# Layer 1 of a CIN tower on unsplit products: one full-precision matmul per tile in place of three passes

## The chip, the cores and the metric

One core of one Trainium2 chip runs the kernel. The metric is the device time of one execution in microseconds (us); lower is better.

## The reference

For 1024 samples, 39 fields are looked up in 39 tables (16 numbers each). With x0 the 39 x 16 matrix of a sample, three layers follow, each of 128 outputs:

```
xk = x0                                   # b f d
for W in (f0, f1, f2):
    z = einsum('bfd,bgd->bfgd', x0, xk).reshape(b, f * g, d)
    xk = einsum('bpd,pm->bmd', z, W)      # outs.append(xk)
result = sum over d of the three outs, concatenated
h = relu([result, dense_ctx] @ W_top1 + b_top1)
h = relu(h @ W_top2 + b_top2);  y = h @ W_top3
```

All is float32.

## The kernel before

The samples go through in 8 chunks (`c`) of 128, a chunk in 4 groups (`g`) of 32 samples, which are 512 columns (sample, number). A group is 4 units (`u`) of 128 columns, and a unit 10 blocks (`b`) of up to 4 fields. So a group has 40 blocks (`k`) and a chunk 160; where the text says block 104, it counts within the chunk. Chunk 0 and the last two are written out, chunks 1 to 5 run in a loop of the program (`chunks`, L257).

Layer 1 of a group is 7 tiles (`t`). Rows of x0, shifted against each other, are multiplied: `pair_b[:, t]` times `pair_a` gives `prod`, 117 x 512. TensorE sums the 7 tiles in the bank `p_x1`. To keep float32 accuracy with the shorter operand type fp32r, every operand is split into a high and a low part, and a tile is three passes: high x high, low weight x high, high weight x low (`layer1`, L854 to L865). VectorE multiplies (`form`, L452, L463), ScalarE rounds to the high part (`high`, L575, L582), VectorE subtracts to get the low part (`low`, L465, L472). Layer 1 is always computed for the next group, in the midst of the present one.

Layer 2 is the bulk: each block is three such passes (L884, L885, L887) into one of 5 banks `p_y`. ScalarE empties blocks 0, 3, 5, 7 of a unit, scaled by x0 (`scale_block`, L604), VectorE the other six, scaled and summed (`sum_block`, L512). POOL adds the parts of a unit (`join`, L386 to L403). Layer 3 contracts with x0 (`contract`, L768; `layer3`, L782), and the top layers follow (L793 to L815); these are plain float32 matmuls, put among the layer-2 blocks of later groups and of the next chunk.

x0 of the next chunk is gathered by POOL (L376, indirect DMA), transposed by TensorE (L742, after blocks 86, 92, 98 and 104), evacuated by ScalarE (L547), stored twice to memory (L563), and read back by SP as `pair_a` and `pair_b` (L319, L333). Behind four of these loads SP's queue holds the load of the ids of the next chunk but one (L302), and POOL waits for those ids inside `join` of unit 10, before its last add.

Every engine runs its own program in order and waits on semaphores. What stands where is set by tables of block numbers:

```
L1_PROD, L1_HIGH, L1_LOW, L1_MULTIPLY = ([4 * t + at for t in range(T1)] for at in (0, 2, 3, 9))
X1_HIGH, X1_LOW = 34, 35
```

So tile t is multiplied after VectorE's block 4t, rounded after ScalarE's block 4t + 2, subtracted after block 4t + 3, and its matmuls follow TensorE's block 4t + 9; `x1_out` and `x1_in` hand the finished layer 1 on after blocks 34 and 35. `prod`, `prod_high` and `prod_low` have two places each.

Of the kernel before, what the change touches and what calls it, by code (L numbers as in the profile page):

```python
# [28 lines left out]
def build_cin_tower(nc, dense_ctx, ids, tables, W_top1, b_top1, W_top2, b_top2, W_top3, f0, f1, f2, out):  # L29
# [58 lines left out]
    L1_PROD, L1_HIGH, L1_LOW, L1_MULTIPLY = ([4 * t + at for t in range(T1)] for at in (0, 2, 3, 9))  # L88
# [25 lines left out]
    with ExitStack() as ctx:  # L114
# [9 lines left out]
        w1_high = sb("w1_high", [R1, T1, M], fp32r)  # L124
        w1_low = sb("w1_low", [R1, T1, M], fp32r)
# [19 lines left out]
        prod = sb("prod", [R1, 2, N])  # L145
        prod_high = sb("prod_high", [R1, 2, N], fp32r)
        prod_low = sb("prod_low", [R1, 2, N], fp32r)
# [43 lines left out]
        high_ready = sem("high_ready")  # L191
        low_ready = sem("low_ready")
# [233 lines left out]
        def _(dve):  # L426
# [20 lines left out]
            for n, (low, whole, high) in enumerate(((w1_low, f0_sb, w1_high), (w2_low, f1_sb, w2_high))):  # L447

                dve.wait_ge(weights_high, n + 1)
                dve.tensor_tensor(low[:], whole, high[:].bitcast(fp32), ALU.subtract).then_inc(weights_split, 1)  # L450

            def form(c, g, t):  # L452
# [9 lines left out]
                wait(dve, low_ready, n - 1)  # L462
                dve.tensor_tensor(prod[:, place(n, 2), :], pair_b[:, t, :], pair_a[:], ALU.mult).then_inc(prod_ready, 1)  # L463

            def low(c, g, t):  # L465

                n = T1 * group(c, g) + t

                dve.wait_ge(high_ready, value(n + 1))

                wait(dve, prod_used, n - 1)
                dve.tensor_tensor(prod_low[:, place(n, 2), :], prod[:, place(n, 2), :],  # L472
                                  prod_high[:, place(n, 2), :].bitcast(fp32), ALU.subtract).then_inc(low_ready, 1)
# [44 lines left out]
            for t in range(T1):  # L518
                form(0, 0, t)
                if t:  # L520
                    low(0, 0, t - 1)
            low(0, 0, T1 - 1)
            x1_in(0, 0)

            def body(c):
                for g in range(GRP):
                    for k in range(GB):
# [4 lines left out]
                        if not is_last(c, g):  # L532
                            if k in L1_PROD:
                                form(*after(c, g), L1_PROD.index(k))
                            if k in L1_LOW:
                                low(*after(c, g), L1_LOW.index(k))
# [6 lines left out]
        def _(act):  # L543
# [30 lines left out]

            def high(c, g, t):  # L575

                n = T1 * group(c, g) + t

                act.wait_ge(prod_ready, value(n + 1))

                wait(act, prod_used, n - 1)
                act.activation(prod_high[:, place(n, 2), :], prod[:, place(n, 2), :], ACT.Copy).then_inc(high_ready, 1)  # L582
# [365 lines left out]
```

## Time and profile before

| | |
|---|---|
| median of 3 runs | 1538.77 us (1536.1 to 1541.17) |
| span of the profiled execution, first to last instruction | 1541.0 us |
| granted TensorE clock, mean | 0.980 |
| TensorE matmul / weight load busy | 1404.6 / 1115.1 us |
| VectorE / ScalarE / POOL busy | 1190.1 / 872.7 / 1043.7 us |

Of the profiled execution the span is what is shown; no whole time stands beside it, and the three runs lie from 4.9 us below it to 0.2 us above. Busy time of TensorE counts a matmul until its modelled end, which overlaps the next one, so steps from start to start say more than durations.

### The profile page before, as it was taken

The page shows a single profiled execution, that of the slowest core. Times are in us where ns is not written, and L with a number is a line of the kernel's source. Part 1 is how long each engine was busy: PE and PEld are TensorE (multiplying, and loading weights), DVE is VectorE, ACT ScalarE, POOL GpSimd, SP SyncE. Part 2 cuts the span into 40 slices and gives each one's busy share as a digit, 9 for nine tenths or more (in the row PEclk, how much of TensorE's full clock was granted, in tenths as well). Part 3 has the DMA queues.
Part 4 walks back from the last instruction along what each step waited for, and adds up shares of the span by engine and source line. Part 5 has one row for each costly group of instructions (what it writes and reads, how often), then busy time and mean ns, then how long its engine had stood idle before and what let it go on. Part 6 is the DMA issues. An engine that isn't in the chain of part 4 may idle for free.

```text
span 1541.0 us, 26196 instructions
## 1 busy us (share of the span) xinstructions
PE 1404.6 (91%) x6072; PEld 1115.1 (72%) x6072; DVE 1190.1 (77%) x3473; ACT 872.7 (57%) x2805; POOL 1043.7 (68%) x958
## 2 busy tenths in 40 slices
PE   0199999999899988999899998999989999999998
PEld 0067777887678766887768876788767877788776
DVE  1089989679895889858897798967989589977980
ACT  1056756457563666546665475645856367745770
POOL 7658868766786748856588666876578675644560
PEclk9999999999999999999999999999999999999999
DMA  9421131111211121111221103111121112110000
GB/s 260 92 76 53 27 94 49 39 47 47 59 48 32 47 74 49 54 28 28 75 55 47 28 27 94 49 41 47 38 63 49 34 46 74 51 44 29 23 1 0
DMA packets 39903, 81.55 MB, mean 53 GB/s; under 512 B 10502, under 2 KB 19056, under 8 KB 39658
## 3 DMA queue, kind: packets, MB, share of 16 engines
q1 hardware_dynamic: 26824, 71.99, 14.9%
q0 software_dynamic: 9984, 2.58, 2.2%
q10 hardware_dynamic: 2928, 5.12, 1.4%
q8 instruction: 61, 1.00, 0.3%
q14 instruction: 106, 0.87, 0.2%
HBM read 74.54 MB, written 8.23 MB: 54 GB/s over the span
## 4 chain that ended last, share of the span: by engine, by line
PE 61%; DVE 9%; POOL 8%; issue 7%; DMA 6%; ACT 6%; SPq 2%; DVEq 0%; ACTq 0%; POOLq 0%
PE p_y L884 13%; PE p_y L887 12%; PE p_y L885 12%; PE p_top L782 10%; DVE sum_y L512 6%; POOL emb L376 4%; DMA ids_sb<-in_ids 3%; ACT scaled_y L604 3%; PE p_cross L768 3%; PE p_x L862 2%; PE p_x L863 2%; PE p_x L864 2%; DVE prod L463 2%; ACT x_diag L613 2%; DMA x_twice<-x0T 2%
## 5 line engine op out<-in xcount | busy, mean ns | idle before, releaser
L604 ACT ACTIVATE scaled_y<-p_y,x0R 128x128 f32<-128x128 f32 x2048 | 582.8, 374 | 383.2 <-PE p_y L887 313.1
L512 DVE SCALAR_TENSOR_TENSOR sum_y<-p_y,x0R,sum_y 128x128 f32<-128x128 f32 x2432 | 672.4, 340 | 114.6 <-PE p_y L887 113.5
L884 PE MATMUL p_y<-w_high,x_high 128*128 128x512 f32 (+1 forms) x1280 | 569.7, 445 | 52.8 <-ACT scaled_y L604 28.3
L887 PE MATMUL p_y<-w_high,x_low 128*128 128x512 f32 (+1 forms) x1280 | 506.4, 396 | 1.9 <-DMA emb<-in_tbl,ids_sb 1.9
L885 PE MATMUL p_y<-w_low,x_high 128*128 128x512 f32 (+1 forms) x1280 | 506.2, 395 | 0.0
L376 POOL DMA_INDIRECT emb<-in_tbl,ids_sb x312 | 317.5, 1017 | 95.0 <-issue 68.2
L884 PEld LDWEIGHTS p_y<-w_high,x_high 128*128 128x128 f32 x1280 | 247.3, 193 | 146.1 <-DVE sum_y L512 42.2
L887 PEld LDWEIGHTS p_y<-w_high,x_low 128*128 128x128 f32 x1280 | 245.6, 192 | 54.8 <-DMA emb<-in_tbl,ids_sb 2.3
L885 PEld LDWEIGHTS p_y<-w_low,x_high 128*128 128x128 f32 x1280 | 248.4, 194 | 50.1 <-issue 0.4
L386 POOL TENSOR_TENSOR scaled_y<-scaled_y 128x512 f32<-128x512 f32 x128 | 167.1, 1305 | 138.6 <-ACT scaled_y L604 137.3
L582 ACT ACTIVATE prod_high<-prod 117x512 fp32r<-117x512 f32 x224 | 143.5, 641 | 189.9 <-DVE prod L463 184.1
L394 POOL TENSOR_TENSOR scaled_y<-scaled_y,sum_y 128x512 f32<-128x512 f32 x128 | 198.2, 1549 | 68.1 <-DVE sum_y L512 61.6
L463 DVE TENSOR_TENSOR prod<-pair_b,pair_a 117x512 f32<-117x512 f32 x224 | 193.8, 865 | 61.8 <-DMA pair_b<-x_twice 34.7
L390 POOL TENSOR_TENSOR scaled_y<-scaled_y 128x512 f32<-128x512 f32 x128 | 182.1, 1422 | 76.3 <-ACT scaled_y L604 67.5
L512 DVE SCALAR_TENSOR_TENSOR sum_y<-p_y,x0R,scaled_y 128x128 f32<-128x128 f32 x512 | 143.5, 342 | 97.1 <-PE p_y L887 51.0
L472 DVE TENSOR_TENSOR prod_low<-prod,prod_high 117x512 fp32r<-117x512 f32 x224 | 198.4, 886 | 4.0 <-ACT prod_high L582 3.9
L782 PE MATMUL p_top<-cross,w 128*128 128x128 f32 x624 | 168.1, 432 | 0.5 <-ACT cross L622 0.5
L782 PEld LDWEIGHTS p_top<-cross,w 128*128 128x128 f32 x624 | 129.6, 209 | 25.2 <-ACT cross L622 1.0
L396 POOL TENSOR_TENSOR scaled_y<-scaled_y 128x256 f32<-128x256 f32 x128 | 111.0, 867 | 10.0
L403 POOL TENSOR_TENSOR x2T<-scaled_y 128x128 f32<-128x128 f32 x128 | 67.2, 525 | 72.6 <-DMA ids_sb<-in_ids 61.4
L862 PE MATMUL p_x<-prod_high,w_high 117*128 117x512 f32 x224 | 91.3, 408 | 14.7 <-DVE prod_low L472 14.5
L768 PE MATMUL p_cross<-x_diag,x2T 128*128 128x320 f32 x256 | 92.8, 444 | 5.6 <-POOL scaled_y L390 1.9
(58 smaller groups left out, 852.3 us busy)
## 6 DMA issues: line engine op xcount, KB each, us to landing
pair_b<-x_twice SPq DMA_DIRECT2D x64, 702.0 KB
pair_a<-x_twice SPq DMA_DIRECT2D x32, 234.0 KB
pair_b<-x_twice SPq DMA_DIRECT2D x32, 234.0 KB
emb<-in_tbl,ids_sb POOLq DMA_INDIRECT x312, 2.5
x_twice<-x0T ACTq DMA_DIRECT2D x32, 156.0 KB
f_fg<-in_L_rec_f SPq DMA_DIRECT2D x2, 760.5 KB
f_gf<-in_L_rec_f SPq DMA_DIRECT2D x2, 760.5 KB
wt<-in_W_top SPq DMA_DIRECT2D x1, 768.0 KB, 17.1
```

The costliest lines, as they stand in the source:

```text
L376: pool.indirect_dma_start(emb[:, f, :], None, tables[f], bass.IndirectOffsetOnAxis(ap=ids_sb[:, f:f + 1], axis=0)).then_inc(gathered, 16)
L386: pool.tensor_tensor(blocks[:, 1], blocks[:, 1], blocks[:, 2], ALU.add).then_inc(joined, 1)
L390: pool.tensor_tensor(blocks[:, 1], blocks[:, 1], blocks[:, 3], ALU.add).then_inc(joined, 1)
L394: pool.tensor_tensor(blocks[:, 1], blocks[:, 1], sum_y[:, u % 2], ALU.add).then_inc(joined, 1)
L463: dve.tensor_tensor(prod[:, place(n, 2), :], pair_b[:, t, :], pair_a[:], ALU.mult).then_inc(prod_ready, 1)
L472: dve.tensor_tensor(prod_low[:, place(n, 2), :], prod[:, place(n, 2), :], prod_high[:, place(n, 2), :].bitcast(fp32), ALU.subtract).then_i ...
L512: dve.scalar_tensor_tensor(sum_y[:, u % 2, i, :], p_y[k % YBANKS][:, i * P:(i + 1) * P], x0R[:, UG * g + u, f:f + 1], scaled_y[:, u % 2, 0 ...
L604: last = act.activation(scaled_y[:, u % 2, a, i, :], p_y[k % YBANKS][:, i * P:(i + 1) * P], ACT.Copy, scale=x0R[:, UG * g + u, BF * b + i: ...
L782: last = pe.matmul(p_top[:, 0:P], w3[:, f, :], cross[:, :, f], start=(f == 0), stop=(f == F - 1))
L884: pe.matmul(bank, x1_high[:, g % 2, columns], high, start=True, stop=False)
L885: pe.matmul(bank, x1_high[:, g % 2, columns], low, start=False, stop=False)
L887: pe.matmul(bank, x1_low[:, g % 2, columns], high, start=False, stop=True).then_inc(y_ready, 1)
```

## The change

The products are no longer split. One float32 matmul per tile takes `prod` and `w1` as they are. `high`, `low`, their buffers, semaphores and weights go; `prod` gets four places; the matmul of a tile follows block 4t + 5 instead of 4t + 9 and waits for `prod_ready`.

```diff
-    L1_PROD, L1_HIGH, L1_LOW, L1_MULTIPLY = ([4 * t + at for t in range(T1)] for at in (0, 2, 3, 9))
+    PRODS = 4
+    L1_PROD, L1_MULTIPLY = ([4 * t + at for t in range(T1)] for at in (0, 5))
...
-        w1_high = sb("w1_high", [R1, T1, M], fp32r)
-        w1_low = sb("w1_low", [R1, T1, M], fp32r)
+        w1 = sb("w1", [R1, T1, M])
...
-        prod = sb("prod", [R1, 2, N])
-        prod_high = sb("prod_high", [R1, 2, N], fp32r)
-        prod_low = sb("prod_low", [R1, 2, N], fp32r)
+        prod = sb("prod", [R1, PRODS, N])
...
-                wait(dve, low_ready, n - 1)
-                dve.tensor_tensor(prod[:, place(n, 2), :], pair_b[:, t, :], pair_a[:], ALU.mult).then_inc(prod_ready, 1)
-
-            def low(c, g, t):
-
-                n = T1 * group(c, g) + t
-
-                dve.wait_ge(high_ready, value(n + 1))
-
-                wait(dve, prod_used, n - 1)
-                dve.tensor_tensor(prod_low[:, place(n, 2), :], prod[:, place(n, 2), :],
-                                  prod_high[:, place(n, 2), :].bitcast(fp32), ALU.subtract).then_inc(low_ready, 1)
+                wait(dve, prod_used, n - PRODS + 1)
+                dve.tensor_tensor(prod[:, place(n, PRODS), :], pair_b[:, t, :], pair_a[:],
+                                  ALU.mult).then_inc(prod_ready, 1)
...
-            def high(c, g, t):
-
-                n = T1 * group(c, g) + t
-
-                act.wait_ge(prod_ready, value(n + 1))
-
-                wait(act, prod_used, n - 1)
-                act.activation(prod_high[:, place(n, 2), :], prod[:, place(n, 2), :], ACT.Copy).then_inc(high_ready, 1)
...
-            act.activation(w1_high[:], f0_sb, ACT.Copy).then_inc(weights_high, 1)
+            act.activation(w1[:], f0_sb, ACT.Copy).then_inc(weights_high, 1)
...
-                at = place(n, 2)
                 if t == 0:
 
                     wait(pe, parts_ready, group(c, g))
 
-                pe.wait_ge(low_ready, value(n + 1))
-                pe.matmul(p_x1[:], w1_high[:, t, :], prod_high[:, at, :], start=(t == 0), stop=False)
-                pe.matmul(p_x1[:], w1_low[:, t, :], prod_high[:, at, :], start=False, stop=False)
-                pe.matmul(p_x1[:], w1_high[:, t, :], prod_low[:, at, :], start=False,
+                pe.wait_ge(prod_ready, value(n + 1))
+                pe.matmul(p_x1[:], w1[:, t, :], prod[:, place(n, PRODS), :], start=(t == 0),
                           stop=(t == T1 - 1)).then_inc(prod_used, 1)
```

Three queues show the new order. First TensorE, in group 0 of chunk 0, from block 7 of the group to the first tile of the next group's layer 1; before:

```order
L884 MATMUL p_y_2<-w2_high,x1_high 128x512
L885 MATMUL p_y_2<-w2_low,x1_high 128x512
L887 MATMUL p_y_2<-w2_high,x1_low 128x512
L884 MATMUL p_y_3<-w2_high,x1_high 128x512
L885 MATMUL p_y_3<-w2_low,x1_high 128x512
L887 MATMUL p_y_3<-w2_high,x1_low 128x512
L884 MATMUL p_y_4<-w2_high,x1_high 128x384
L885 MATMUL p_y_4<-w2_low,x1_high 128x384
L887 MATMUL p_y_4<-w2_high,x1_low 128x384
L862 MATMUL p_x1<-prod_high,w1_high 128x512
L863 MATMUL p_x1<-prod_high,w1_low 128x512
L864 MATMUL p_x1<-prod_low,w1_high 128x512
```

and now, from block 4 of that group:

```order
L848 MATMUL p_y_4<-w2_high,x1_high 128x512
L849 MATMUL p_y_4<-w2_low,x1_high 128x512
L851 MATMUL p_y_4<-w2_high,x1_low 128x512
L848 MATMUL p_y_0<-w2_high,x1_high 128x512
L849 MATMUL p_y_0<-w2_low,x1_high 128x512
L851 MATMUL p_y_0<-w2_high,x1_low 128x512
L828 MATMUL p_x1<-prod,w1 128x512
L848 MATMUL p_y_1<-w2_high,x1_high 128x512
```

The first tile has moved from behind block 9 to behind block 5, and three matmuls have become one. Second, VectorE's queue from the start of the same group; before:

```order
L463 TENSOR_TENSOR prod<-pair_b,pair_a 117x512 [waits low_ready,pair_b_in_0,pair_a_in]
L512 SCALAR_TENSOR_TENSOR sum_y<-p_y,x0R,scaled_y 128x128 [waits tr_evac,scaled,y_ready]
L512 SCALAR_TENSOR_TENSOR sum_y<-p_y,x0R,scaled_y 128x128 x3
L512 SCALAR_TENSOR_TENSOR sum_y<-p_y,x0R,sum_y 128x128 [waits summed,y_ready]
L512 SCALAR_TENSOR_TENSOR sum_y<-p_y,x0R,sum_y 128x128 [waits summed] x3
L472 TENSOR_TENSOR prod_low<-prod,prod_high 117x512 [waits prod_used,high_ready]
L512 SCALAR_TENSOR_TENSOR sum_y<-p_y,x0R,sum_y 128x128 [waits summed,y_ready]
L512 SCALAR_TENSOR_TENSOR sum_y<-p_y,x0R,sum_y 128x128 [waits summed] x3
L463 TENSOR_TENSOR prod<-pair_b,pair_a 117x512 [waits low_ready,pair_b_in_1]
```

and now:

```order
L457 TENSOR_TENSOR prod<-pair_b,pair_a 117x512 [waits prod_used,pair_b_in_0,pair_a_in]
L497 SCALAR_TENSOR_TENSOR sum_y<-p_y,x0R,scaled_y 128x128 [waits tr_evac,scaled,y_ready]
L497 SCALAR_TENSOR_TENSOR sum_y<-p_y,x0R,scaled_y 128x128 x3
L497 SCALAR_TENSOR_TENSOR sum_y<-p_y,x0R,sum_y 128x128 [waits summed,y_ready]
L497 SCALAR_TENSOR_TENSOR sum_y<-p_y,x0R,sum_y 128x128 [waits summed] x3
L497 SCALAR_TENSOR_TENSOR sum_y<-p_y,x0R,sum_y 128x128 [waits summed,y_ready]
L497 SCALAR_TENSOR_TENSOR sum_y<-p_y,x0R,sum_y 128x128 [waits summed] x3
L457 TENSOR_TENSOR prod<-pair_b,pair_a 117x512 [waits prod_used,pair_b_in_1]
```

The multiplications stand where they stood, and the subtraction between them is gone. Third, ScalarE's queue in group 2 of chunk 0, around the evacuation of the last x0 transposes (L547, now L527) and the first store (L563, now L543); before:

```order
L613 ACTIVATE x0_diag<-x0R,own_sample 128x4x40
L582 ACTIVATE prod_high<-prod 117x512 [waits prod_used,prod_ready]
L613 ACTIVATE x0_diag<-x0R,own_sample 128x4x40 x2
L604 ACTIVATE scaled_y<-p_y_3,x0R 128x128 [waits y_ready]
L604 ACTIVATE scaled_y<-p_y_3,x0R 128x128 x3
L613 ACTIVATE x0_diag<-x0R,own_sample 128x4x40 x2
L604 ACTIVATE scaled_y<-p_y_0,x0R 128x128 [waits y_ready]
L604 ACTIVATE scaled_y<-p_y_0,x0R 128x128 x3
L547 ACTIVATE x0T<-p_top 39x4x16x8 [waits tr_ready]
L613 ACTIVATE x0_diag<-x0R,own_sample 128x4x40 x2
L582 ACTIVATE prod_high<-prod 117x512 [waits prod_used,prod_ready]
L563 DMA x0_twice<-x0T 39x2x512 [waits tr_evac]
```

and now:

```order
L584 ACTIVATE x0_diag<-x0R,own_sample 128x4x40 x3
L575 ACTIVATE scaled_y<-p_y_3,x0R 128x128 [waits y_ready]
L575 ACTIVATE scaled_y<-p_y_3,x0R 128x128 x3
L584 ACTIVATE x0_diag<-x0R,own_sample 128x4x40 x2
L575 ACTIVATE scaled_y<-p_y_0,x0R 128x128 [waits y_ready]
L575 ACTIVATE scaled_y<-p_y_0,x0R 128x128 x3
L527 ACTIVATE x0T<-p_top 39x4x16x8 [waits tr_ready]
L584 ACTIVATE x0_diag<-x0R,own_sample 128x4x40 x2
L543 DMA x0_twice<-x0T 39x2x512 [waits tr_evac]
```

The copies into `prod_high` have left the queue, and the rest keeps its order.

## Rows read from the trace of the kernel before

**Rows 1.** The page, part 1: busy time, share of the span, instructions of each engine.

```profile
PE 1404.6 (91%) x6072; PEld 1115.1 (72%) x6072; DVE 1190.1 (77%) x3473; ACT 872.7 (57%) x2805; POOL 1043.7 (68%) x958
```

**Rows 2.** Windows of chunk 3, groups 0 to 3: length, busy PE, PEld, DVE, ACT, POOL, clock.

```profile
615.50:666.32 50.82, 50.82 (x214) 41.57 (x214) 36.60 (x107) 26.49 (x85) 41.71 (x38) 0.97 0.16 42
666.32:714.85 48.53, 48.53 (x225) 39.53 (x225) 36.11 (x105) 25.55 (x84) 32.31 (x31) 1.00 0.16 43
714.85:751.82 36.97, 36.50 (x167) 29.30 (x166) 35.79 (x108) 29.95 (x97) 21.15 (x19) 1.00 0.15 42
751.82:798.74 46.92, 38.73 (x159) 29.73 (x158) 39.93 (x116) 26.12 (x86) 35.11 (x32) 0.93 0.23 68
```

**Rows 3.** Timeline of TensorE, chunk 1, one tile of layer 1: start, length, instruction.

```profile
402.78 0.40 PE L862 MATMUL p_x<-prod_high,w_high 117*128 117x512 f32 x1
403.02 0.39 PE L863 MATMUL p_x<-prod_high,w_low 117*128 117x512 f32 x1
...
403.48 0.43 PE L884 MATMUL p_y<-w_high,x_high 128*128 128x512 f32 x1
```

**Rows 4.** Timeline of TensorE, chunk 3, after block 124; in brackets idle time before, releaser.

```profile
760.83 0.79 PE L884 MATMUL p_y<-w_high,x_high 128*128 128x512 f32 x1 [4.82 <-ACT scaled_y L604]
```

**Rows 5.** Timelines of ACT, PE, SP and POOL, chunk 3, from block 102 on.

```profile
738.58 0.64 ACT L582 ACTIVATE prod_high<-prod 117x512 fp32r<-117x512 f32 x1
...
739.14 0.60 PE L742 MATMUL p_top<-ident,emb 128*39 128x128 f32 x4
...
740.05 0.40 PE L887 MATMUL p_y<-w_high,x_low 128*128 128x512 f32 x1
...
742.39 0.60 ACT L547 ACTIVATE x0T<-p_top 39x512 f32<-39x512 f32 x1
...
750.97 0.38 SPq L302 DMA_DIRECT2D ids_sb<-in_ids  x1
...
759.15 0.45 POOL L403 TENSOR_TENSOR x2T<-scaled_y 128x128 f32<-128x128 f32 x1 [10.19 <-DMA ids_sb<-in_ids]
```

**Rows 6.** Window of the same place, behind the wait.

```profile
760.80:766.50 5.70, 5.67 (x13) 4.33 (x14) 5.60 (x14) 2.89 (x10) 4.94 (x5) 0.51 0.05 6
```

**Rows 7.** Timelines of VectorE and TensorE, chunk 3, group 3, around block 148.

```profile
783.84 1.95 DVE L472 TENSOR_TENSOR prod_low<-prod,prod_high 117x512 fp32r<-117x512 f32 x1
...
786.88 0.44 PE L884 MATMUL p_y<-w_high,x_high 128*128 128x384 f32 x1 [1.22 <-DVE sum_y L512]
```

**Rows 8.** Timeline of TensorE, the jump from chunk 3 to chunk 4.

```profile
798.74 0.49 PE L884 MATMUL p_y<-w_high,x_high 128*128 128x512 f32 x1 [2.03 <-issue]
```

**Rows 9.** The chain that ended last, chunk 3, one contraction: start, time on the chain.

```profile
624.16 0.54 PE p_cross L768 x2
```

**Rows 10.** Timeline of TensorE, chunk 0, block 86.

```profile
171.32 0.50 PE L887 MATMUL p_y<-w_high,x_low 128*128 128x512 f32 x1 [1.91 <-DMA emb<-in_tbl,ids_sb]
```

**Rows 11.** Groups by line and form (busy us, mean ns); line L463's durations.

```profile
L472 DVE TENSOR_TENSOR prod_low<-prod,prod_high 117x512 fp32r<-117x512 f32 x224 | 198.4, 886 | 4.0 <-ACT prod_high L582 3.9
...
L582 ACT ACTIVATE prod_high<-prod 117x512 fp32r<-117x512 f32 x224 | 143.5, 641 | 189.9 <-DVE prod L463 184.1 <-PE p_x L864 5.6
...
L463 DVE TENSOR_TENSOR prod<-pair_b,pair_a x224: 670/724/1793, 70.8 to 1462.1; 117x512 f32<-117x512 f32 x112
```

**Rows 12.** Waits over the whole span: us in total, times, longest us.

```profile
PEld p_y L884 <- DVE sum_y L512: 42.2, 82, 1.7
...
PE p_y L884 <- DVE sum_y L512: 13.5, 19, 1.2
```

**Rows 13.** Timelines of VectorE and TensorE at the start, layer 1 of the first group.

```profile
76.16 0.69 DVE L463 TENSOR_TENSOR prod<-pair_b,pair_a 117x512 f32<-117x512 f32 x1 [4.67 <-DMA pair_b<-x_twice]
...
87.62 0.63 PE L863 MATMUL p_x<-prod_high,w_low 117*128 117x512 f32 x1
88.05 0.63 PE L864 MATMUL p_x<-prod_low,w_high 117*128 117x512 f32 x1
```

**Rows 14.** Timeline of TensorE, chunk 0, after block 124.

```profile
211.17 0.80 PE L884 MATMUL p_y<-w_high,x_high 128*128 128x512 f32 x1 [3.14 <-ACT scaled_y L604]
```

More of the change, by code:

```diff
@@ L190, in build_cin_tower @@
         prod_ready = sem("prod_ready")
-        high_ready = sem("high_ready")
-        low_ready = sem("low_ready")
         prod_used = sem("prod_used")
@@ L445, in _ @@
             dve.wait_ge(setup_done, 6)
-            for n, (low, whole, high) in enumerate(((w1_low, f0_sb, w1_high), (w2_low, f1_sb, w2_high))):
-                dve.wait_ge(weights_high, n + 1)
-                dve.tensor_tensor(low[:], whole, high[:].bitcast(fp32), ALU.subtract).then_inc(weights_split, 1)
+            dve.wait_ge(weights_high, 2)
+            dve.tensor_tensor(w2_low[:], f1_sb, w2_high[:].bitcast(fp32), ALU.subtract).then_inc(weights_split, 1)
             def form(c, g, t):
@@ L519, in _ @@
                 form(0, 0, t)
-                if t:
-                    low(0, 0, t - 1)
-            low(0, 0, T1 - 1)
             x1_in(0, 0)
@@ L534, in body @@
                                 form(*after(c, g), L1_PROD.index(k))
-                            if k in L1_LOW:
-                                low(*after(c, g), L1_LOW.index(k))
                             if k == X1_LOW:
@@ L690, in _ @@
             x0R_batch(0, 0)
-            for t in range(T1):
-                high(0, 0, t)
             x1_out(0, 0)
-            act.wait_ge(weights_split, 2)
+            act.wait_ge(weights_split, 1)
             def body(c):
@@ L703, in body @@
                         if not is_last(c, g):
-                            if k in L1_HIGH:
-                                high(*after(c, g), L1_HIGH.index(k))
                             if k == X1_HIGH:
@@ L903, in _ @@
             x0R_batch(0, 0)
-            pe.wait_ge(weights_split, 2)
+            pe.wait_ge(weights_high, 1)
+            pe.wait_ge(weights_split, 1)
             for t in range(T1):
```

## The prediction, made before the changed kernel was run

> **What bounds the kernel now.** I read the page first: TensorE is busy 91% of the span, VectorE 77%, POOL 68% [rows 1]. A busy share alone doesn't say who ends the wait, so I then split one chunk of the steady loop (chunk 3, 183.24 us) into its four groups [rows 2]. In groups 0 and 1 TensorE is busy for the whole stretch (50.82 of 50.82 us, 48.53 of 48.53); in group 2 for 36.50 of 36.97. Only group 3 leaves it idle, 8.2 of 46.92 us. VectorE is close behind in group 2 alone (35.79 us). Since a busy row of this profile also counts a matmul's tail, I checked the starts: the passes of layers 1 and 2 begin 0.23 to 0.24 us apart with nothing between [rows 3]. So TensorE really is the bound in three groups of four.
>
> Group 3 has three holes. Block 124 is followed by 4.82 us without matmul [rows 4], because POOL stands 10.19 us before its last add of unit 10, waiting for the ids of the next chunk but one [rows 5]. The granted clock, 1.00 in group 2, is 0.51 in the 5.7 us behind the wait [rows 2, 6], the lower of its two levels, 1.2 instead of 2.4 GHz. Later TensorE waits 1.22 us for a bank that VectorE hadn't emptied, while one `prod_low` took 1.95 us [rows 7]. At the loop's jump 2.03 us pass that no semaphore explains [rows 8].
>
> **The change part by part.**
>
> *TensorE, the cost.* A tile of layer 1 now takes 0.70 us (402.78 to 403.48, three passes of 512 columns) [rows 3]. The new one is a plain fp32 product with contiguous operands. The kernel already has one of these: the contraction of 320 columns, two instructions, holds TensorE 0.54 us [rows 9]. For 512 columns that is 0.54 x 512/320 = 0.864 us. So a tile costs 0.164 us more, not less, although three matmuls become one in the code. There are 224 tiles (32 groups of 7): if each showed, 224 x 0.164 = 36.7 us.
>
> Full-precision products are four passes by the Trainium skill ("FP8 and Floating Point Precision", TensorE Precision Notes). Four passes at 0.233 us would be 0.93 us a tile. The row gives 3.7 of those passes; the row decides, and the rule's price is a rival below.
>
> *Which tiles show.* The tile moves from block 9 + 4t of a group to block 5 + 4t. What TensorE does between the x0 transposes of block 104 and block 124 ends in the ids wait, whose length is fixed by the transfers; a tile there is free. That holds 3 tiles before (blocks 105, 109, 113), 2 after (105, 109), in six chunks (0 to 5; the last two fetch no ids). In chunk 0 TensorE also waits at block 86 for the gathered rows of chunk 1 (1.91 us) [rows 10], which POOL issues at its own pace: ahead of it lie 14 tiles before, 15 after (block 85 joins them). Of the 217 tiles of the loop there show 217 - 14 - 18 = 185 before, 129.5 us, and 217 - 15 - 12 = 190 after, 164.2 us. **Cost: +34.7 us.**
>
> *VectorE, the relief.* 224 subtractions go, 198.4 us busy [rows 11], 6.2 us a group. The path gets of this only what TensorE waits for VectorE: 13.5 us in the whole run once matmuls have drained, 42.2 us counted from the weight loads [rows 12]. So the gain lies between 0 and 42.2; I take 11, since it is nearest to the 13.5 (the larger figure counts time in which the matmul before still ran), less a little for multiplications that stay (724 ns at the median, 1793 at most) [rows 11]. In groups 0 and 1 the relief has nothing to shorten.
>
> *ScalarE, the relief.* 224 copies of 0.64 us go, 143.5 us busy [rows 11]. One of them stands ahead of the last x0 evacuation, on the chain that ends the ids wait: copy, diagonal, scaling, evacuation at 742.39, store, four pair loads, ids at 750.97, landing at about 759 [rows 5]. Without it the chain can begin 0.64 us sooner. The upper end is the 2.6 us by which that evacuation starts after the transposes end (739.74). I take 0.64, because the evacuation also stands behind the scaling of block 105, whose last pass only starts at 740.05. Six waits: **-3.8 us**. The SP queue's instructions and waits are unchanged, and POOL's too.
>
> *The start.* VectorE's multiplication of tile 1 waits for its pairs until 76.16, and the last pass begins at 88.05 at the lower level, 0.43 us a pass, so layer 1 ends at 88.48 [rows 13]. The new one: products from 76.85 (0.69 us later), six tiles of 2 x 0.864 us at that level, end at about 87.3: **-1 us** (0 to -5, the last if TensorE ran at the upper level).
>
> *Waits that the change adds.* TensorE now waits for `prod_ready` at block 4t+5; VectorE multiplies after its share of block 4t. So one block and a half, some 1.0 us, covers a multiplication of 0.72 us. In group 3 that is thin, but there the queue loses the subtractions ahead of it (0.89 us in the mean, 1.95 the one above [rows 7, 11]); in groups 0 and 1 VectorE idles. I charge nothing; if the cover went, a late product would hold TensorE for at most the 1 us by which the slowest multiplication is longer than the median, in 14 tiles a chunk: bounded by the gain of 11 that I would then lose.
>
> The weight copies at the start (one subtraction fewer) lie under the gather and cost nothing.
>
> **Sum.** +34.7 - 11 - 3.8 - 1 = **+18.9 us** on the profiled execution's 1541.0 us span, 1560 us. That span lies 2.2 us above the median of the three runs, 1538.77 us (the slowest of them was 1541.17), so against the median I say **1558 us**, 1.2% slower. About 0.3%, 4.6 us, is what a measurement of this kernel can tell from no change.
>
> **The rivals.**
>
> *The relief stays off the path.* VectorE's saved time only becomes idle time, and products come late behind POOL's adds, so no wait shrinks. For it: TensorE was busy throughout groups 0 and 1 already [rows 2]. Against: the 1.22 us wait in group 3 does end with VectorE [rows 7]. Time: 1538.8 + 34.7 = 1573.5.
>
> *A tile costs 0.93 us.* Here the new tile would cost a third more than the three passes of now (0.70 x 4/3); 217 tiles x 0.066 us more gives up to +14 us, so 1572. Against it stands the 0.54 us row [rows 9].
> This is what the four passes of the Trainium skill, cited above, would make of it.
>
> *VectorE is the bound, and TensorE's extra time is paid back.* If all 42.2 us [rows 12] were real path time, half of it returned would be 21 us; with the start at -5 the sum is 34.7 - 21 - 3.8 - 5 = +5, so 1538.8 + 5, about 1543, at the edge of no change. For it: group 2 has VectorE at 97%. Against: TensorE is at 99% there too.
>
> *The ids wait breaks open: faster.* This is one mechanism with a threshold. If the evacuation at 742.39 followed the transposes at once, the chain would gain 2.6 us; the wait would shrink from 4.8 to 2.2 us, and if the clock then held, another 2.7 us (half of the 5.7 us at 0.51 [rows 6]) would come back in each of six chunks: 6 x 5.3 = 32 us instead of my 3.8. 1558 - 28 = 1530, faster. It decides at the wait after which the clock no longer falls: in chunk 0 it fell after 3.14 us idle [rows 14], so the wait must end well below that, and 0.64 us off 4.8 isn't enough. Against it too: TensorE now reaches block 124 earlier, with two tiles instead of three on the way.
>
> That the change doesn't do what it says is not a case here: the new order shows one matmul a tile and no subtraction and no copy.
>
> **How the numbers follow.** Forecast 0.64; relief lost 0.10; dearer tile 0.10; VectorE the bound 0.09, counted as no change; ids wait open 0.07, counted as faster. Slower: 0.64 + 0.10 + 0.10 = 0.84. The forecast's own range is 1548 to 1568 (gain from VectorE 0 to 13.5 and more, start 0 to -5). To leave out no more than 2 in 10 the range reaches up to the dear cases, 1573, and down to 1541 for half of the no-change case.
>
> **What would show it.** Right: tiles of two instructions 0.43 us apart; groups 0 and 1 of a steady chunk still with TensorE busy throughout, each longer by 7 x 0.164 = 1.1 us (about 52.0 and 49.7); the wait after block 124 still 4 to 5 us with the clock at about half behind it; waits of TensorE for VectorE's sums in group 3 mostly gone; VectorE's busy time down by some 200 us with no gain to match. Wrong: groups 0 and 1 unchanged or shorter (then fp32 columns are cheaper than the contraction says); an ids wait under 3 us with the clock up; or new waits of the line-828 matmuls for `prod`.

## The result, and the profile after

The changed kernel takes **1530.05 us** (median of 15 runs, 1523.83 to 1538.35), the kernel before 1540.28 (15 runs, 1536.1 to 1544.92). The ratio is 0.9935 [0.9919, 0.9951]: **faster** by 0.65%, which is under 2% but clear of no change, where 1.2% slower was forecast; it lies below the range. The profiled execution has a span of 1528.7 us (before 1541.0), so the two traces differ by about as much as the medians. Part 1 of its page answers to [rows 1]:

```profile
PE 1421.9 (93%) x5848; PEld 1066.1 (70%) x5848; DVE 1045.5 (68%) x3248; ACT 761.0 (50%) x2581; POOL 991.6 (65%) x958
```

TensorE became 17 us busier in a span that became 12 us shorter: it idles less. POOL, whose program didn't change, is 52 us less busy. Chunk 3 in its four groups, and the stretch behind the ids wait, against [rows 2, 6]:

```profile
599.05:652.24 53.19, 51.21 (x208) 38.64 (x208) 35.94 (x110) 23.10 (x79) 40.01 (x40) 1.00 0.13 39
652.24:701.85 49.61, 49.61 (x218) 38.15 (x217) 30.91 (x98) 21.69 (x77) 30.74 (x31) 1.00 0.14 41
701.85:739.88 38.03, 37.57 (x160) 28.03 (x160) 31.61 (x99) 26.69 (x90) 19.91 (x19) 1.00 0.14 41
739.88:781.51 41.63, 38.32 (x152) 27.77 (x151) 32.93 (x102) 22.60 (x79) 31.21 (x30) 0.96 0.25 74
...
747.60:753.30 5.70, 5.65 (x17) 3.85 (x17) 5.31 (x18) 3.31 (x13) 4.92 (x5) 0.70 0.05 6
```

Groups 1 and 2 are 1.08 and 1.06 us longer: that is the price of seven tiles, 0.154 us each (0.164 forecast). Group 0 is longer by 2.37, more than the tiles, and group 3 is **5.29 us shorter**. Three places in group 3 and at the border to the next chunk explain that. The first is the ids wait (timelines of SP, POOL and TensorE; against [rows 4, 5]):

```profile
738.53 0.36 SPq L298 DMA_DIRECT2D ids_sb<-in_ids  x1
...
745.97 0.45 POOL L399 TENSOR_TENSOR x2T<-scaled_y 128x128 f32<-128x128 f32 x1 [9.85 <-DMA ids_sb<-in_ids]
...
747.65 0.80 PE L848 MATMUL p_y<-w_high,x_high 128*128 128x512 f32 x1 [3.27 <-ACT scaled_y L575]
```

Idle time before the restart fell from 4.82 to 3.27 us, and the clock behind it is 0.70 in the mean instead of 0.51. The second is the jump (timeline of TensorE; before, [rows 8]):

```profile
781.34 0.34 PE L851 MATMUL p_y<-w_high,x_low 128*128 128x384 f32 x1
781.51 0.39 PE L848 MATMUL p_y<-w_high,x_high 128*128 128x512 f32 x1
...
787.48 1.13 PE L828 MATMUL p_x<-prod,w 117*128 117x512 f32 x2 [0.36 <-DVE prod L457]
788.51 0.50 PE L848 MATMUL p_y<-w_high,x_high 128*128 128x512 f32 x1
```

The 2.03 us that no semaphore explained are gone: the first block of chunk 4 follows in the pass's own rhythm. Instead, block 5 with its tile takes 2.26 us (786.25 to 788.51), where 1.16 is the undisturbed value, and the tile waits for its product. VectorE's timeline says why: VectorE has a hole of the same kind at its own jump. It was there before (first line), under TensorE's; now TensorE arrives early enough to meet it.

```profile
801.79 0.69 DVE L463 TENSOR_TENSOR prod<-pair_b,pair_a 117x512 f32<-117x512 f32 x1 [2.22 <-issue]
```

```profile
781.65 2.93 DVE L497 SCALAR_TENSOR_TENSOR sum_y<-p_y,x0R,sum_y 128x128 f32<-128x128 f32 x11
786.73 0.69 DVE L457 TENSOR_TENSOR prod<-pair_b,pair_a 117x512 f32<-117x512 f32 x1 [2.15 <-issue]
```

The waits over the whole run (total us, times, longest) show all three. First two rows of the kernel before that [rows 12] don't hold, then the changed kernel:

```profile
PEld p_y L884 <- ACT scaled_y L604: 34.8, 23, 5.8
...
PE p_y L884 <- issue: 8.6, 4, 2.3
```

```profile
PEld p_y L848 <- DVE sum_y L497: 34.1, 97, 1.0
...
PEld p_y L848 <- ACT scaled_y L575: 26.6, 24, 4.0
...
PE p_x L828 <- DVE prod L457: 15.9, 9, 9.4
```

The `issue` row (four jumps, 8.6 us) has no successor. TensorE's weight loads wait 8 us less for VectorE's sums and 8 us less for ScalarE (that is the ids wait); the waits for `prod` are new, 9.4 us of them at the start, where there was such a wait before too. From block to block, the step at the four jumps falls by 9.2 us in sum, and block 5 of chunks 2 to 5 gives 6.7 of them back: the two traces differ by 2.5 us there. Last, one queue of instruction packets from part 3 of the page (packets, MB, share), before and after:

```profile
q8 instruction: 61, 1.00, 0.3%
```

```profile
q8 instruction: 24, 0.39, 0.1%
```

Queue q8 moves packets of 16 KB. Before, there are nine in each of chunks 2 to 4, with two close around each jump (796.0 and 799.2 us at the jump of [rows 8]). After, there is none between 392.5 and 1146.4 us, that is in chunks 2 to 5. The prediction uses no such row.

### The profile page after: what moved, and what is told of

Its sections match the earlier page's. It is cut to its first block, busy times and chain, and to the rows that moved or that the text cites. A ratio compares the mean times of both kernels' runs of the same rounds, so it can differ in the third digit from the quotient of the medians.

```text
span 1528.7 us, 24690 instructions
## 1 busy us (share of the span) xinstructions
PE 1421.9 (93%) x5848; PEld 1066.1 (70%) x5848; DVE 1045.5 (68%) x3248; ACT 761.0 (50%) x2581; POOL 991.6 (65%) x958
## 4 chain that ended last, share of the span: by engine, by line
PE 73%; POOL 8%; DMA 6%; ACT 4%; issue 4%; DVE 2%; SPq 2%; POOLq 0%; DVEq 0%; ACTq 0%
PE p_y L848 15%; PE p_y L851 14%; PE p_y L849 14%; PE p_x L828 11%; PE p_top L749 10%; POOL emb L372 4%; PE p_cross L735 4%; DMA ids_sb<-in_ids 3%; ACT scaled_y L575 3%; DVE sum_y L497 2%; DMA x_twice<-x0T 2%; SPq L315 1%; POOL scaled_y L390 1%; PE p_top L773 1%; PE p_top L761 1%
## 5 line engine op out<-in xcount | busy, mean ns | idle before, releaser
L848 PE MATMUL p_y<-w_high,x_high 128*128 128x512 f32 (+1 forms) x1280 | 641.4, 501 | 23.9 <-ACT scaled_y L575 19.4
L851 PE MATMUL p_y<-w_high,x_low 128*128 128x512 f32 (+1 forms) x1280 | 500.9, 391 | 0.0
L849 PE MATMUL p_y<-w_low,x_high 128*128 128x512 f32 (+1 forms) x1280 | 500.4, 391 | 0.0
L372 POOL DMA_INDIRECT emb<-in_tbl,ids_sb x312 | 304.2, 975 | 96.3 <-issue 74.9
L828 PE MATMUL p_x<-prod,w 117*128 117x512 f32 x448 | 238.4, 616 | 15.9 <-DVE prod L457 15.9
L457 DVE TENSOR_TENSOR prod<-pair_b,pair_a 117x512 f32<-117x512 f32 x224 | 215.3, 962 | 48.9 <-DMA pair_b<-x_twice 34.0
L390 POOL TENSOR_TENSOR scaled_y<-scaled_y,sum_y 128x512 f32<-128x512 f32 x128 | 177.4, 1386 | 68.9 <-DVE sum_y L497 62.6
L828 PEld LDWEIGHTS p_x<-prod,w 117*128 117x128 f32 x448 | 86.0, 196 | 38.7 <-issue 13.9
L392 POOL TENSOR_TENSOR scaled_y<-scaled_y 128x256 f32<-128x256 f32 x128 | 100.3, 784 | 10.0
L584 ACT ACTIVATE x_diag<-x0R,own_sample 128x160 f32<-128x160 f32 x256 | 93.6, 447 | 0.0
```

What stands on the lines that cost most here:

```text
L372: pool.indirect_dma_start(emb[:, f, :], None, tables[f], bass.IndirectOffsetOnAxis(ap=ids_sb[:, f:f + 1], axis=0)).then_inc(gathered, 16)
L390: pool.tensor_tensor(blocks[:, 1], blocks[:, 1], sum_y[:, u % 2], ALU.add).then_inc(joined, 1)
L457: dve.tensor_tensor(prod[:, place(n, PRODS), :], pair_b[:, t, :], pair_a[:], ALU.mult).then_inc(prod_ready, 1)
L828: pe.matmul(p_x1[:], w1[:, t, :], prod[:, place(n, PRODS), :], start=(t == 0), stop=(t == T1 - 1)).then_inc(prod_used, 1)
L848: pe.matmul(bank, x1_high[:, g % 2, columns], high, start=True, stop=False)
L849: pe.matmul(bank, x1_high[:, g % 2, columns], low, start=False, stop=False)
```

## The experiments

Ratios are to the kernel before on the same chip. The change has three parts: the fp32 tile, VectorE's relief (no subtraction) and ScalarE's relief (no copy). The first four runs set the tile against the relief and against the tile's place, runs 5, 6 and 11 test the instruction fetch, 7 and 8 the ids wait, 9 and 10 part the relief, 12 puts together what was learned.

**1. The tile alone.** The kernel before with the fp32 tile on the plain product; copy and subtraction go on, unused:

```
-    prod = sb("prod", [R1, 2, N])
+    prod = sb("prod", [R1, 4, N]);  w1 = sb("w1", [R1, T1, M])
-    pe.matmul(p_x1[:], w1_high[:, t, :], prod_high[:, at, :], ...)   # and the two other passes
+    pe.matmul(p_x1[:], w1[:, t, :], prod[:, place(n, 4), :], ...)    # still behind low_ready
```

> Edit: the kernel before with the full-precision matmul alone; VectorE's subtractions and ScalarE's copies go on, their results unused, the tile stays behind block 9+4t. Theory A (the two parts of the change add up: TensorE pays 0.16 us a tile, the freed VectorE and ScalarE give more than that back): about +30 us, 1565 to 1576, ratio 1.017 to 1.023. Theory C (the full-precision tiles themselves give the time back, by holding TensorE's clock at the upper level): 1545 or less, with layer 1 of the first group over 4 us earlier and the clock behind the ids wait up sooner.

1555.35 us (1552.25 to 1558.41), ratio 1.0090 [1.0072, 1.0108]. So the tile alone costs 0.9%, some 14 us, and fits neither theory. Groups 1 and 2 of chunk 3 are 49.61 and 38.02, as in the changed kernel. Layer 2 starts at 89.52 us, hardly sooner than before (90.09), because the products arrive at the pace of VectorE's two operations (timeline of TensorE, start). Although both engines still do all their work, the 24 packets of the changed kernel are there (page part 3), the hole at the jump is gone, and the six ids waits are as short as in the changed kernel (24.7 us in sum from block 124 to 125, 33.5 before):

```profile
82.95 1.13 PE L864 MATMUL p_x<-prod,w 117*128 117x512 f32 x2 [0.53 <-DVE prod_low L474]
```

```profile
q8 instruction: 24, 0.39, 0.1%
```

**2, 3. The relief alone, at two places of the tile.** Three fp32r passes, on a product that VectorE rounds itself; neither copy nor subtraction; tile behind block 9 + 4t, and behind 5 + 4t:

```
-    prod = sb("prod", [R1, 2, N])          # and prod_high, prod_low
+    prod = sb("prod", [R1, 4, N], fp32r)
-    pe.matmul(p_x1[:], w1_high[:, t, :], prod_low[:, at, :], ...)
+    pe.matmul(p_x1[:], w1_high[:, t, :], prod[:, at, :], ...)        # the first two passes on prod too
```

> Edit: the changed kernel's VectorE and ScalarE (no subtraction, no copy, four places), but three passes per tile, behind block 9+4t, as before. The low part of the products is left out, so the sum is computed from products rounded once. Theory A: the relief alone is worth what the change gave plus TensorE's cost, 10 + 35 = 45 us: 1495, ratio 0.97. Theory B (the gain comes from the tile's earlier place and not from the relief): 1535 to 1540.

> Edit: as e2_relief_9, with the tile behind block 5+4t as in the change. The low part of the products is left out here too. Theory A: within 5 us of e2_relief_9. Theory B: 10 us or more faster than e2_relief_9.

1507.0 us (1505.83 to 1511.82), ratio 0.9793 [0.9772, 0.9814], and 1511.97 (1509.36 to 1512.85), ratio 0.9817 [0.9800, 0.9833]. The relief is worth 32 us, twice what the prediction gave it; 45 were expected of it, the change's gain and the tile's whole price. The place is worth 5 us at most, in favour of the old one. Waits of the weight loads in the first of the two, against the 42.2 of [rows 12] and the 34.8 above:

```profile
PEld p_y L854 <- ACT scaled_y L578: 24.3, 14, 4.7
...
PEld p_y L854 <- DVE sum_y L500: 14.9, 27, 1.1
```

Together 38 us less; the span is 37 us shorter, 6 of them at the start (84.17 us), which these rows don't hold. So the row counted from the weight loads comes nearer than the one after drained matmuls, which falls by 9.4 us (13.5 to 4.1). As a price it doesn't hold everywhere, see run 10.

**4. The changed kernel with its tile at the old place** (`at in (0, 9)` instead of `(0, 5)`).

> Edit: the changed kernel with the tile back behind block 9+4t, all else as changed. Theory A: 1525 to 1530, up to 6 us less than the changed kernel, since the first tile behind the loop's jump no longer waits for its product. Theory B: back to 1540 or more.

1530.31 us (1525.11 to 1532.24), ratio 0.9929 [0.9903, 0.9955]. The move does nothing to the time: block 5 of chunks 2 to 5 is as long without a tile behind it (2.26 to 3.24 us), now in a wait for VectorE's sums. So far: relief -32 us, fp32 tile on top of it 0.9935 - 0.9793 = +22 us.

**5. The loop's pass as long as before.** TensorE executes 1708 instructions in a pass of the changed chunk loop (counted in the trace over chunk 3, with weight loads, register work and waits); before, 1764. Here 56 come back (the two waits of a turn become one instruction; 1764 are counted again), none of which moves data:

```
+    if t == 124 and not isinstance(c, int):
+        for _ in range(56):
+            pe.wait_ge(weights_high, 1); pe.wait_ge(weights_split, 1)    # both long reached
```

> The changed kernel with 56 extra instructions on TensorE's queue in each pass of the chunk loop: waits on two counts that have long been reached, 28 pairs twice over, all right behind block 124, where TensorE stands still for some 3 us anyway. The loop's pass is then exactly as long in instructions as before the change (1764 in the trace, against 1708). Theory A (the 2 us hole at the loop's jump is TensorE fetching its instructions again, which the shorter pass of the changed kernel no longer has to): the instruction queue's packets come back from 24 to about 60, block 159 of chunks 1 to 5 takes 2 to 3 us longer than in the changed kernel, and the time rises by 5 to 8 us to 1535 to 1539. Theory B (the hole went because VectorE or the tile's two instructions reach the jump otherwise): packets may change, block 159 does not, time 1529 to 1533.

1539.08 us (1535.66 to 1542.89), ratio 0.9999 [0.9986, 1.0012]: the whole gain is gone. Queue and jump (page part 3, timeline of TensorE):

```profile
q8 instruction: 60, 0.98, 0.3%
```

```profile
786.94 0.34 PE L855 MATMUL p_y<-w_high,x_low 128*128 128x384 f32 x1
789.47 0.49 PE L852 MATMUL p_y<-w_high,x_high 128*128 128x512 f32 x1 [2.19 <-issue]
```

Theory A holds, at the upper edge of its window: the hole comes and goes with the fetches, not with what the instructions do. But the padding also made the step behind block 124 0.8 to 1.7 us longer (5.2 us in chunks 1 to 5, against 4.1 to 4.4 in four of them and 3.6 in chunk 5), so the 9 us aren't all the jump's. Hence run 11.

**6. The reverse: three-pass style with a short loop.** Run 2 without its third pass, 1708 instructions in a pass:

```
-    pe.matmul(p_x1[:], w1_low[:, t, :], prod[:, at, :], start=False, stop=False)
-    pe.matmul(p_x1[:], w1_high[:, t, :], prod[:, at, :], start=False, ...)
+    pe.matmul(p_x1[:], w1_low[:, t, :], prod[:, at, :], start=False, ...)
```

> The relief run (three passes on products that VectorE rounds itself, tile at 9) with the third pass left out, so the layer leaves out the products' low part; the pass of the loop is then as short as the changed kernel's (1708 instructions) but with fp32r passes and no fp32 tile. Theory A (instruction refetch): no packets between chunks 2 and 5, no hole at block 159, and beside this the tiles' own 0.23 us each (217 tiles, 50 us if all of it is visible), so 1452 to 1475. Theory B (the fp32 tile or its rate closed the hole): hole of 2 to 3 us at block 159 and about 60 packets, as in the relief run.

1477.66 us (1476.82 to 1478.64), ratio 0.9602 [0.9583, 0.9622], 2.7 us above theory A's window; beside the passes, the ids waits grew, from 24.6 us in run 2 to 33.1. The 24 packets and the missing hole are as it said, with not one fp32 tile in the kernel (what is left before the first block is a wait for VectorE):

```profile
760.74 0.50 PE L853 MATMUL p_y<-w_high,x_high 128*128 128x512 f32 x1 [0.26 <-DVE x_low L466]
```

**7, 8. The ids load one group earlier, in the changed kernel and in the one before.** On SP's queue it stood behind the pair loads that wait for the stored x0:

```
-    if g == GRP - 1 and has_second_next(c):
+    if g == GRP - 2 and has_second_next(c):
         load_ids(c + 2)
```

> The changed kernel with the ids of the next chunk but one loaded one group earlier on SP's queue (ahead of the pair loads that wait for the stored x0, instead of behind them). Theory A (the wait behind block 124 is the chain x0 evacuation, store, ids load, GpSimd): six waits of 3.5 to 4.4 us shrink to under 1 us and the slow stretch behind each, 1 to 1.7 us, goes too: 24 to 30 us, 1500 to 1507. Rival B (GpSimd's own joins set the hole, ids are only the last of two that come together): at most 5 us, 1525 to 1530.

> The kernel before with the same one edit of SP's order. Theory A: six holes of 4.0 to 6.2 us and 1.5 to 2.7 us of slow stretch behind them go, 30 to 42 us: 1498 to 1510. If the change's gain came through the ids chain, the changed order leaves the kernel before level with the changed kernel or ahead of it; if the gain came from VectorE's waits elsewhere, the kernel before stays 8 us or more behind it (1512 or more).

The changed kernel: **1494.23 us** (1492.65 to 1497.03), ratio 0.9709 [0.9690, 0.9727], 36 us under the change alone and more than expected. The ids are now issued 41 us before block 124 instead of 5 us before it (timelines of SP and TensorE), the block after 124 follows at once, and the granted clock of the profiled run is 0.997 in the mean, 0.983 in the changed kernel:

```profile
683.40 0.35 SPq L298 DMA_DIRECT2D ids_sb<-in_ids  x1
...
724.88 0.40 PE L848 MATMUL p_y<-w_high,x_high 128*128 128x512 f32 x1
...
725.58 0.40 PE L848 MATMUL p_y<-w_high,x_high 128*128 128x512 f32 x1
```

The kernel before: 1515.17 us (1510.51 to 1516.13), ratio 0.9833 [0.9813, 0.9853], outside the 1498 to 1510 expected. The ids wait is gone there too, but the next thing is late: VectorE's first product of the next group waits for its pairs, and TensorE for VectorE (timelines of VectorE and TensorE):

```profile
741.64 1.09 DVE L463 TENSOR_TENSOR prod<-pair_b,pair_a 117x512 f32<-117x512 f32 x1 [3.48 <-DMA pair_a<-x_twice]
```

```profile
743.82 0.50 PE L884 MATMUL p_y<-w_high,x_high 128*128 128x512 f32 x1 [2.90 <-DVE sum_y L512]
```

So with the ids out of the way the change is worth 21 us instead of 10, and the kernel before stays behind, as expected if the gain comes from VectorE. That the ids wait swallowed the other 11 is one reading: part of them is this wait for the pairs, which the changed kernel meets less (run 7's group 3 is 37.15 us, here 44.21).

**9, 10. Each engine's relief by itself.** First without the subtraction (copy kept, third pass on `prod_high`), then without the copy (VectorE rounds, and keeps a second operation):

```
-    dve.tensor_tensor(prod_low[...], prod[...], prod_high[...].bitcast(fp32), ALU.subtract)      # run 9
```

```
-    act.activation(prod_high[...], prod[...], ACT.Copy)                                          # run 10
-    dve.tensor_tensor(prod_low[...], prod[...], prod_high[...].bitcast(fp32), ALU.subtract)
+    dve.tensor_tensor(prod_low[...], prod[...].bitcast(fp32), prod[...].bitcast(fp32), ALU.max)  # prod is fp32r
```

> The kernel before without VectorE's subtraction; ScalarE's copy and the three passes stay, and the third pass reads the rounded product once more, so the layer leaves out the products' low part. Both engines relieved at once gave 33 us with three passes. Theory V (the relief is VectorE's, and GpSimd's through it): 22 to 33 us of that, 1507 to 1518, with the gather wait of chunk 0 gone and the hole behind block 124 shorter by over 1 us. Theory S (ScalarE's copies were what delayed the chain and the banks): at most 10 us, 1529 or more.

> The kernel before without ScalarE's copy: VectorE rounds the product as it writes it, and keeps a second operation for each tile with the subtraction's shape and place (the maximum of the product with itself, written as the low part, so the output leaves out the true low part). Theory V: at most 8 us, 1531 to 1540, the gather wait of chunk 0 stays. Theory S: 20 us or more, 1510 to 1520. If each engine's part only helps when the other's is gone too, both runs stay above 1525.

1506.62 us (1503.74 to 1512.77), ratio 0.9794 [0.9768, 0.9820], and 1527.02 (1524.13 to 1532.22), ratio 0.9918 [0.9892, 0.9944]. The subtraction alone gives as much as both together. The copy alone gives 13 us (between the theories), and nothing once the subtraction is gone. Both shorten the six ids waits by the same 10.7 us (33.5 to 22.8 in sum), and the start by 4.7 and 3.5 us. Of run 10's 15.8 us shorter span that leaves 1.6; of run 9's 39.3 it leaves some 24, which the copy doesn't give. The gather wait of chunk 0 stayed in run 9, against the expectation: there TensorE reached block 86 sooner. Waits of run 9, then of run 10:

```profile
PEld p_y L869 <- ACT scaled_y L589: 24.1, 23, 5.2
...
PEld p_y L869 <- DVE sum_y L502: 18.0, 31, 1.1
```

```profile
PEld p_y L870 <- DVE sum_y L511: 53.1, 105, 1.7
...
PEld p_y L870 <- ACT scaled_y L594: 22.5, 14, 4.6
```

In run 9 the row of the sums falls by 24.2 us, as the time that is left does. In run 10 it rises by 10.9, and with ScalarE's row the sum falls by 1.4 only, while the span falls by 15.8: there the rows don't tell the time.

**11. The padding spread out.** The same 56 instructions, one behind each even block from 4 to 114, where TensorE has work in hand:

```
+    if t in range(4, 116, 2) and not isinstance(c, int):
+        pe.wait_ge(weights_high, 1); pe.wait_ge(weights_split, 1)
```

> The changed kernel with the same 56 extra instructions in a pass of the loop as the first padded run, but one behind each of 56 blocks between block 4 and block 114, where TensorE has work in hand and the extra instruction can be read ahead: the wait behind block 124 is then not lengthened (5.2 us back to 4.4 us). Theory A (refetch): packets about 60, hole of 2 to 3 us back at block 159, group 0 of the next chunk shorter by 1.5 to 2.5 us as VectorE's own jump is covered again; net plus 3 to 5 us, 1533 to 1535. Theory C (the extra 9 us of the first padded run came from the padding itself): 1529 to 1531 with no hole at block 159.

1535.06 us (1527.82 to 1541.89), ratio 0.9970 [0.9952, 0.9988], at the upper edge of theory A's window, with the queue at 60 packets and the jumps back (waits):

```profile
PE p_y L851 <- issue: 8.5, 4, 2.2
```

Against the change that is 0.35%, 5 us; from the two intervals (half-widths added as squares) it is 2 to 9. It is less than the 8.5 us of holes, because VectorE's jump is hidden under TensorE's again (block 5 of chunk 4 with its tile: 1.16 us, not 2.26).

**12. No jumps, early ids.** The changed kernel of run 7 with the chunk loop written out on every engine:

```
-    body(0)
-    with eng.Fori(0, LASTC - 2) as before_c: body(Linear(before_c, 1, 1))
-    body(LASTC - 1); body(LASTC)
+    for c in range(CHUNKS): body(c)
```

> The changed kernel with the early ids load and with the chunk loop written out on every engine, so that no engine jumps back and no count is computed in a register. Theory A (what is left of the holes at chunk borders is the jump itself: VectorE's 2.3 to 2.5 us with no releaser, under which the tile of block 5 waits): chunks 2 to 5 come down from 176.5 us to chunk 6's 174.4, block 5 from 2.28 to 1.16 us, in all 6 to 10 us: 1484 to 1488. Rival (the border's wait is the new chunk's own work on VectorE, or the longer code has to be fetched during the whole run and costs as much): 1491 to 1497.

**1483.83 us** (1479.86 to 1487.96), ratio 0.9629 [0.9601, 0.9656]: the lowest of the kernels that leave nothing of the layer out, 3% under the changed kernel and 10 us under run 7. As theory A expected, chunks 2 to 5 take 174.1 us and block 5 1.16. Chunk 3 in its four groups, and its instruction packets:

```profile
577.79:628.03 50.24, 50.24 (x207) 38.89 (x207) 35.14 (x107) 23.14 (x79) 37.14 (x36) 1.00 0.14 41
628.03:677.65 49.62, 49.62 (x218) 38.17 (x217) 31.16 (x99) 21.75 (x77) 30.98 (x31) 1.00 0.14 42
677.65:715.51 37.86, 37.56 (x160) 28.02 (x159) 31.53 (x99) 26.73 (x90) 22.91 (x23) 1.00 0.16 44
715.51:751.93 36.42, 36.42 (x151) 26.97 (x151) 33.34 (x104) 22.69 (x79) 31.87 (x32) 1.00 0.29 83
```

```profile
q8 instruction: 46, 0.75, 0.2%
```

TensorE is busy throughout groups 0, 1 and 3, and group 0 is back at 50.24 us. More packets than in the changed kernel, yet no hole: here, fetched in a straight line, the code arrived while TensorE worked; the holes of the other runs stood at jumps. The loop's counting in registers is gone too, and no run parts it from the jumps.

## Why the prediction was wrong

The sum was +34.7 - 11 - 3.8 - 1 = +18.9 us; it came out at -10. By the ratios of the runs: relief -32 instead of -15.8, tile some +27 instead of +34.7, instruction fetch -5 instead of nothing. The three errors, 16, 8 and 5 us, are the 29 between forecast and result.

- **VectorE's relief, and the step that failed: "I take 11, since it is nearest to the 13.5".** It is true that only waited-for time comes back. But of the two rows that give it, the smaller one leaves out every wait under which the matmul before still drained. The runs show more: run 9, the subtraction alone, gives some 24 us beside the start and the ids wait, where 11 were put, and its row of 42.2 falls by 24.2. In run 2 the rows and the time also go together; in run 10 they don't, so 42.2 is no price either. The rival that took the 42.2 as real, VectorE as the bound, was nearer; it halved it and kept the +34.7.
- **The ids wait, -3.8.** I charged the one copy that stands ahead of the last evacuation, 0.64 us. In chunks 1 to 5 that evacuation starts 2.9 us behind the start of the last transposes before, and 2.0 behind it in the changed kernel, in run 9, which keeps the copy, and in run 10, which doesn't: 0.9 us a wait, whichever engine is relieved (run 1, which relieves neither, has 2.3). From block 124 to 125 the six waits add up to 33.5 us before and 24.6 after: -8.9, and some of the cold stretch behind comes on top. The part beyond the 0.9 lies between the issue of the ids load and POOL's add, 8.2 to 8.7 us before and 7.0 to 7.9 after in these chunks; its cause stays open, since it runs from 6.6 to 9.0 within run 9 alone, and run 1 has 24.7 in sum too. The rival "ids wait breaks open" named a time of 1530, which is what came, yet by another sum, so by luck: the wait did not open, and run 7, which opens it, shows 36 us. Nor would its wait of 2.2 us have been sure to keep the clock: behind the 1.91 us of block 86 [rows 10] the same trace grants 0.50 from 172.5 to 175.9 us.
- **The tile's price was right, its share on the path wasn't.** 0.154 us were measured against 0.164, and the four-pass rival (1572) falls: seven tiles would have cost 1.6 us a group. But 34.7 us asked that nearly every tile shows. The fp32 tile cost 14 us beside the split (run 1) and 22 without it; with the 5 us of run 11 added back that is 19 and 27. The rest probably stood in waits that TensorE would have had anyway; this is a difference of runs, not followed tile by tile, and so not shown.
- **The jump was in no term.** "2.03 us pass that no semaphore explains" was read, shown and then taken as fixed. It was the change that removed it: with 56 instructions fewer in a pass the hole is gone, with them it is back (runs 1, 5, 6, 11).
  The Trainium skill ("Runtime: NRT & Kernel Launch", Instruction fetch mechanics) would have given this rival: TensorE's instruction memory is refilled in blocks of 16 KiB, 256 instructions, and a taken branch whose target it no longer holds has to fetch it before going on. The trace agrees in the size of the packets and in the place of the hole.
- **"I charge nothing" for late products.** Right in groups 1 and 2 (1.08 and 1.06 us longer, tiles alone), wrong in group 0: 53.19 us instead of 52.0, and new waits for `prod` at the jumps, one of the signs of being wrong. Not slow multiplications but VectorE's own jump did it, uncovered by the disappearance of TensorE's. In run 12, where VectorE jumps no more, group 0 is 3 us shorter; half of that came with the early ids already (51.69 in run 7).
- **The start, -1, was -4.3 us** (90.09 to 85.83). Run 1 shows that the fp32 tile brings 0.6 of this; the runs without the subtraction bring 5 to 6 (84.17, 85.41). It belongs to the relief. The -1 held TensorE to the lower level; in the changed kernel the tiles run without a hole from 76.11 us, and the granted clock rises from 0.5 to 1.0 at 81.96.
- **"POOL unchanged"** held for its program and not for its times, see the last section.
- Right were: groups 1 and 2, TensorE throughout busy in group 1, VectorE's sums hardly waited for once matmuls have drained (13.5 to 2.6 us), and the tile's place and the added wait as worth nothing by themselves (run 4).

Two things stay open. Between 1708 and 1764 instructions no run shows where the border lies. And the -5 us of the fetch are a difference of two ratios; with their intervals it could be 2 or 9.

## What to carry to other kernels

A relief can give back more than the waits behind drained matmuls show (here some 24 us, where that row had 13.5), and the row counted from the weight loads comes nearer without being a price; the relief alone, as a run of its own, settles it. Look for the one chain (here the ids) that swallows what it frees: one moved line gave 36 us, more than three times the change. Read the instruction packets of the profile against the loop's jumps: here a gap marked `issue` at the loop's border went with the loop's length in instructions, so such a gap may vanish, or appear, with an edit that makes the pass shorter or longer. When a hole disappears, look for the next engine's hole that it had covered.

## What the runs showed of the hardware that was not expected

**TensorE's instructions are fetched again in every pass of a long loop, and not at all in a slightly shorter one.** 1764 instructions a pass: 60 or 61 packets of 16 KB, and 2 to 3 us without work at each of four jumps. 1708: 24 packets, none in chunks 2 to 5, no hole (runs 5 and 11 against the change, run 6 against run 2, run 1 against the kernel before). Written out straight: 46 packets and no hole (run 12). The page of the Trainium skill cited above gives 2048 instructions as TensorE's room; both passes are below that, and still the longer one did not stay. It says too that a taken branch has to fetch when its target isn't in a window of two such blocks; here the shorter pass, over six blocks of 256 long, was run four times over without a packet. In both points the measurement decides.

**VectorE's two-input operations and POOL's additions slow each other.** With 224 subtractions fewer, the POOL addition that reads VectorE's sums got shorter, although POOL's code is the same, and VectorE's multiplications got longer (groups by line, before, then after; busy us, mean ns):

```profile
L394 POOL TENSOR_TENSOR scaled_y<-scaled_y,sum_y 128x512 f32<-128x512 f32 x128 | 198.2, 1549 | 68.1 <-DVE sum_y L512 61.6
```

```profile
L390 POOL TENSOR_TENSOR scaled_y<-scaled_y,sum_y 128x512 f32<-128x512 f32 x128 | 177.4, 1386 | 68.9 <-DVE sum_y L497 62.6
```

VectorE's multiplication went from 865 to 962 ns in the mean, 21.5 us in all, which is part of why its busy time fell by 145 us and not by 198; the rest isn't followed here. Sorted by what runs beside them in the two traces: a multiplication that meets no addition of POOL takes 0.68 us before and after, one that meets such an addition 0.93 before and 1.10 after; the POOL addition above takes 1.28 us before and after when it meets no two-input operation of this kind (multiplication or subtraction), and 1.69 and 1.51 when it does. Without the subtraction but with the copy the POOL row has 1382 ns, with two VectorE operations but no copy 1551: it is VectorE's second operation that counts. The Trainium skill ("SBUF — State Buffer", Who interferes with whom) has the rule: a VectorE instruction with two inputs in SBUF contends with a POOL instruction that reads SBUF, and the order of issue decides who is blocked. That the two contend agrees with the 0.68 and 1.28 us alone against the longer times together; no figure here shows who came first.
